# A macaron layer on one core: weights carried in the expert rows, dense rounds and last-batch routing reordered, attention transposes paired

**Trace summary.** One profiled execution on the slowest core, in us unless ns is written; L12 is line 12 of the kernel. 1 busy time (PEld: TensorE's weight loads), 2 busy tenths in 40 slices (PEclk: granted clock), 3 DMA queues, 4 the chain that ended last, 5 costly groups with the idle time before them and its releaser, 6 DMA issues. The chain is left out here.

```text
span 864.2 us, 19687 instructions
## 1 busy us (share of the span) xinstructions
PE 783.8 (91%) x6713; PEld 735.4 (85%) x6713; DVE 611.1 (71%) x1603; ACT 519.0 (60%) x1394; POOL 374.1 (43%) x511
## 2 busy tenths in 40 slices
PE   2996999968999999999999999999999949999955
PEld 2896788957899999999999999999999948888855
DVE  5675344646777888888988888888887834555598
ACT  3552444316777877877878878878878732244210
POOL 3677750337530364454444543643022040346382
PEclk9999899989999999999999999999999979999978
DMA  9570697534910001101100100100000039845561
GB/s 291 206 268 14 214 342 238 172 105 161 360 64 1 26 26 51 36 16 45 44 8 30 51 2 22 50 5 13 1 7 5 2 104 310 233 126 163 210 265 49
DMA packets 86340, 93.67 MB, mean 108 GB/s; under 512 B 6840, under 2 KB 78778, under 8 KB 86050
## 3 DMA queue, kind: packets, MB, share of 16 engines
q1 hardware_dynamic: 76832, 72.17, 26.1%
q0 software_dynamic: 9216, 20.11, 7.2%
q10 hardware_dynamic: 194, 0.14, 0.1%
HBM read 63.78 MB, written 38.14 MB: 118 GB/s over the span
## 5 line engine op out<-in xcount | busy, mean ns | idle before, releaser
L427 POOL DMA_INDIRECT slot_x<-route_xn,route_scatter_at x64 | 63.1, 985 | 169.2 <-DVE route_xn L413 152.1
L2098 ACT ACTIVATE attn_prob<-attn_ps_s,attn_neg_max 128x256 f32<-128x256 f32 x256 | 118.6, 470 | 24.2 <-DVE attn_neg_max L2191 23.7
L2119 ACT ACTIVATE attn_ot_hi<-attn_ps_o,all_bias 128x256 fp32r<-128x256 f32 x128 | 60.5, 472 | 64.6 <-PE attn_ps_o L62 63.3
L2196 DVE TENSOR_TENSOR attn_prob_t_lo<-attn_ps_pt,attn_prob_t_hi 128x512 fp32r<-128x512 f32 x128 | 87.3, 682 | 0.5 <-ACT attn_prob_t_hi L2106 0.5
L2191 DVE TENSOR_REDUCE attn_neg_max<-attn_ps_s 128x2 f32<-128x512 f32 x128 | 86.9, 679 | 0.0
L2217 DVE SCALAR_TENSOR_TENSOR attn_ot_lo<-attn_ps_o,all_bias,attn_ot_hi 128x256 fp32r<-128x256 f32 x128 | 61.3, 479 | 33.3 <-ACT attn_ot_hi L2119 32.0
L2002 PE MATMUL attn_ps_pt<-all_ident,attn_prob 128*128 128x128 f32 x512 | 77.1, 273 | 3.3 <-DVE attn_prob L2212 2.7
L2028 PE MATMUL attn_ps_y<-all_wo_hi,attn_ot_lo 128*128 128x256 f32 x256 | 75.8, 296 | 3.4 <-DVE attn_ot_lo L2217 3.2
L2106 ACT ACTIVATE attn_prob_t_hi<-attn_ps_pt 128x512 fp32r<-128x512 f32 x128 | 76.5, 598 | 0.4 <-PE attn_ps_pt L2002 0.4
L61 PE MATMUL attn_ps_o<-attn_prob_t_lo,attn_vals_hi 128*128 128x256 f32 x256 | 72.4, 283 | 0.0
L62 PE MATMUL attn_ps_o<-attn_prob_t_hi,attn_vals_hi 128*128 128x256 f32 x256 | 72.4, 283 | 0.0
(11 more groups left out here) (376 smaller groups left out, 2646.5 us busy)
## 6 DMA issues: line engine op xcount, KB each, us to landing
routed<-all_zeros SPq DMA_DIRECT2D x4, 2048.0 KB, 19.0
experts_weights<-routed SPq DMA_DIRECT2D x8, 1024.0 KB, 13.5
slot_x<-all_zeros SPq DMA_DIRECT2D x3, 1408.0 KB, 10.7
experts_slot_in<-slot_x SPq DMA_DIRECT2D x16, 264.0 KB, 3.1
ffn_weights<-in_L_ffn_Wg SPq DMA_DIRECT2D x16, 256.0 KB, 4.4
ffn_weights<-in_L_ffn_Wu SPq DMA_DIRECT2D x16, 256.0 KB, 4.8
ffn_weights<-in_L_ffn_Wd SPq DMA_DIRECT2D x16, 256.0 KB, 5.8
slot_y<-ffn_slot_out SPq DMA_DIRECT2D x16, 256.0 KB, 5.3
```

What stands on the lines that cost most here:

```text
L427: pool.indirect_dma_start(self.W["slot_x"], bass.IndirectOffsetOnAxis(ap=self.scatter_at[n][:, jk:jk + 1], axis=0), self.columns.xn[n][:, ...
L2098: op = act.activation(prob[c % 2][:, j, :], ps_s[c % 2][:, j, :], ACT.Exp, bias=neg_max[c % 2][:, j:j + 1], accum_out=row_sum[c % 2][:, j: ...
L2196: dve.tensor_tensor(prob_t[c % 2][1][:, :, :], ps_pt[c % 2][:, :, :], prob_t[c % 2][0][:, :, :].bitcast(F32), ALU.subtract).then_inc(pt_re ...
```

**Starting point.**

- time, median of 3 runs: 867.83 us (864.71 to 868.79)
- profiled execution: its own time, its span: 866.08 us, 864.2 us
- mean granted TensorE clock: 0.978 of full speed
- PE busy, share of the span: 783.8 us, 91%
- DVE / ACT / POOL busy: 611.1 / 519.0 / 374.1 us

**Reference program.**

```python
x = x + 0.5 * ffn(layernorm(x))
x = x + attn(layernorm(x))
x = x + 0.5 * ffn(layernorm(x))

def attn(x):        # 16 query heads, 4 key/value heads, head size 128
    Q, K, V = x @ Wq + bq, x @ Wk + bk, x @ Wv + bv
    a = softmax(Q K^T / sqrt(128))
    return (a V) @ Wo + bo

def ffn(x):         # N = 2048 tokens, 64 experts of width 64, capacity 64, K = 4
    scores = softmax(x @ Wr + router_bias)
    topk_scores, topk_idx = top_k(scores, K)
    w = topk_scores / topk_scores.sum(-1)
    pos = rank of the token within its expert   # a slot is valid if pos < CAP
    y = (silu(xb @ Wg) * (xb @ Wu)) @ Wd        # xb: the tokens of each expert
    out[tok] += y[eid, pos] * (w * valid)
    return out + sum over s of (silu(x @ Sg[s]) * (x @ Su[s])) @ Sd[s]
```

**Change tried.** The routing weights travel in the slot rows (`WIDE` grows from D + 8 to D + 12), and ScalarE multiplies an expert's output row by its weight as it copies it out of PSUM; the sum over four rows at the end is three plain additions, all on VectorE. In the last phase batch 7's transposes, logits and ranks stand at other places of rounds 0 and 1, the second half of each down projection stands one round later, the first batch's transposed columns are made in the attention's last batch (`NEXT`), and the slots of batch 6 are scattered after the attention has ended. In the attention, two heads' transposes stand together at even steps, and queries, scores and exponentials are one head further ahead. In the first phase the dense products of the last two batches stand behind the last ranks. The scale and shift of a layer norm are made with fewer operations on GpSimd.

```diff
-WIDE = D + 2 * K
+WIDE = D + 3 * K
...
     def pool_scale(self, pool, b):
         pool.wait_ge(self.var_ready, at(b + 1))
-        pool.tensor_tensor(self.scale_shift[:, 0, :], self.variance[:, :], self.W["half"][:, :], ALU.pow)
-        pool.drain()
-        pool.tensor_tensor(self.scale_shift[:, 1, :], self.minus_mean[:, :], self.scale_shift[:, 0, :], ALU.mult)
-        pool.drain()
-        pool.tensor_copy(self.norm[:, b, :, :], self.scale_shift[:, :, :]).then_inc(self.scale_ready, 1)
+        pool.tensor_tensor(self.norm[:, b, 0, :], self.variance[:, :], self.W["half"][:, :], ALU.pow).then_inc(self.power, 1)
+        pool.wait_ge(self.power, at(b + 1))
+        pool.tensor_tensor(self.norm[:, b, 1, :], self.minus_mean[:, :], self.norm[:, b, 0, :], ALU.mult).then_inc(self.scale_ready, 1)
...
-            dve.tensor_tensor(self.W["weight"][:, b, :], self.weight_raw[:, :, :].rearrange("p j k -> p (j k)"),
-                              self.kept[:, :], ALU.mult)
+            dve.tensor_tensor(self.columns.xn[n][:, :, D + 2 * K:WIDE], self.weight_raw[:, :, :],
+                              self.kept[:, :].rearrange("p (j k) -> p j k", k=K), ALU.mult).then_inc(self.tags_ready, 1)
...
-            act.activation(self.slot_out[n % self.SLOTS][:, :, :], self.ps_y[n % 2][:, :, :], ACT.Copy).then_inc(self.out_ready, 1)
+            act.wait_ge(self.row_ready, self.at(q + 1))
+            for r in range(self.PAIRS):
+                op = act.activation(self.slot_out[n % self.SLOTS][:, r, :], self.ps_y[n % 2][:, r, :], ACT.Copy,
+                                    scale=self.row[n % self.SLOTS][:, r, 1:2])
+            op.then_inc(self.out_ready, 1)
...
+    DENSE = NB - 2
...
-                    gate_up(b, 0)
+                    if b < DENSE:
+                        gate_up(b, 0)
                     if b + 1 < NB:
                         to_logits(b + 1)
-                    else:
-                        ranks(b)
-                    gate_up(b, 1)
-                    if b + 1 < NB:
-                        ranks(b)
+                    if b < DENSE:
+                        gate_up(b, 1)
+                    ranks(b)
                     if b > 0:
                         table(b - 1)
+                    if 0 < b <= DENSE:
                         down(b - 1)
+                gate_up(DENSE, 0)
+                gate_up(DENSE, 1)
                 table(NB - 1)
-                down(NB - 1)
+                gate_up(DENSE + 1, 0)
+                gate_up(DENSE + 1, 1)
+                down(DENSE)
+                down(DENSE + 1)
...
-        xt = [[m.sb(f"xt{u}{part}", [P, C, S], F32R) for part in ("hi", "lo")] for u in range(2)]
+        xt = [W["xt0"], [m.sb(f"xt1{part}", [P, C, S], F32R) for part in ("hi", "lo")]]
...
                 columns1.pool_scale(pool, LAST)
+                router.pool_dispatch(pool, LAST - 1, 0)
                 router.pool_dispatch(pool, LAST, 1)
                 pool.wait_ge(W["routed_zeroed"], 4 * DMA)
                 experts.pool_steps(pool)
-                for n, b in enumerate(POOLS):
...
-                    pool_combine(pool, W, gathered[b], weight, b, combined_pool)
...
-                def round_(b, u, between=lambda: None):
+                def round_(b, u, between=lambda: None, late=lambda: None):
                     shared.pe_gate_up(pe, b, u, 0)
+                    between()
                     if exists(b + 1):
                         columns.pe_transposes(pe, b + 1, 1 - u)
-                    between()
+                    if b not in (0, EARLY):
+                        shared.pe_down(pe, b - 1, 1)
                     shared.pe_gate_up(pe, b, u, 1)
-                    for half in range(2):
-                        shared.pe_down(pe, b, half)
-
-                columns.pe_transposes(pe, 0, 0)
-                columns1.pe_transposes(pe, LAST, 1)
-                round_(0, 0, lambda: router.pe_logits_t(pe, LAST, 0))
-                router.pe_logits(pe, LAST)
-                round_(1, 1, lambda: router.pe_rank(pe, LAST))
+                    late()
+                    shared.pe_down(pe, b, 0)
+
+                round_(0, 0, lambda: columns1.pe_transposes(pe, LAST, 1), lambda: router.pe_logits_t(pe, LAST, 0))
+                round_(1, 1, lambda: router.pe_logits(pe, LAST), lambda: router.pe_rank(pe, LAST))
...
+    AFTER = {4: (), 5: (0, 1), 6: (2, 3), 7: (4, 5)}
...
                 def routed(b):
-                    dve.drain()
-                    dve.wait_ge(gather_dma[b], DMA)
-                    combine(dve, W, gathered[b], b, combined)
+                    dve.wait_ge(gather_dma[b], DMA)
+                    rows = gathered[b][:, :, :].rearrange("p (j k) d -> p j k d", k=K)
+                    dve.tensor_tensor(sums[:, :, :, :], rows[:, :, 0:2, :], rows[:, :, 2:4, :], ALU.add)
+                    dve.drain()
+                    dve.tensor_tensor(total[:, :, :], sums[:, :, 0, :], sums[:, :, 1, :], ALU.add)
+                    dve.drain()
+                    dve.tensor_tensor(W["x"][:, b, :, :], W["x"][:, b, :, :], total[:, :, :], ALU.add).then_inc(combined, 1)
+                    dve.drain()
...
                 for b in range(EARLY, NB):
-                    round_(b, b % 2, close=lambda: routed(own[b - EARLY]))
-                for b in own[NB - EARLY:]:
+                    round_(b, b % 2, close=lambda: [routed(r) for r in AFTER[b]])
+                shared.dve_add(dve, LAST)
+                for b in range(SUMMED, NB):
                     routed(b)
...
                 columns1.pool_scale(pool, NB - 2)
-                router.pool_dispatch(pool, NB - 2, 0)
-                for n in range(2):
-                    router.rows_sent(pool, n, NB // 2 - n)
...
-                    if exists(i, c + 2):
-                        transposes(i, c + 2)
+                    if c % 2 == 0:
+                        for k in (c + 2, c + 3):
+                            if exists(i, k):
+                                transposes(i, k)
+                    if exists(i, c + 6):
+                        queries(i, c + 6)
                     if exists(i, c + 5):
-                        queries(i, c + 5)
-                    if exists(i, c + 4):
-                        scores(i, c + 4)
+                        scores(i, c + 5)
...
+                    if is_last(i, c) and c % H == NEXT:
+                        pe.wait_ge(next_rows, 1)
+                        pe.wait_ge(router.rank_read, at(NB - 1))
+                        for d in range(C):
+                            for j in range(J):
+                                mm = pe.transpose(ps_prep[:, d * S + j * P:d * S + (j + 1) * P], xn[0][:, j, d:D:C], W["ident"][:, :])
+                        mm.then_inc(next_psum, 1)
```

More of the change, by code:

```diff
@@ L201, in pool_credits @@
         pool.sem_inc(self.scale_ready, CREDIT + self.made)
+        pool.sem_inc(self.power, CREDIT + self.made)
     def act_credits(self, act):
@@ L286, in __init__ @@
         self.weight_raw = m.sb("weight_raw", [P, J, K])
-        self.scatter_at = [m.sb(f"scatter_at{n}", [P, J * K], U32) for n in range(ring)]
+        self.scatter_at = W["scatter_at"]
         self.logits_t_psum, self.logits_psum, self.rank_psum = m.sems("logits_t_psum logits_psum rank_psum")
@@ L308, in act_rows @@
     def act_rows(self, act, b, n):
-        act.activation(self.columns.xn[n][:, :, D + K:WIDE], self.W["row_of"][:, b, :, :], ACT.Copy)
+        act.activation(self.columns.xn[n][:, :, D + K:D + 2 * K], self.W["row_of"][:, b, :, :], ACT.Copy)
     def rows_sent(self, engine, n, before):
@@ L478, in dve_hidden @@
         dve.drain()
-        dve.wait_ge(self.y_psum, at(b))
+        dve.wait_ge(self.down_psum, at(2 * b + half - 1))
         dve.tensor_tensor(self.hidden[:, q, :], self.tanh[half][:, :, :], self.ps_gu[:, q, 1, :], ALU.mult).then_inc(self.hidden_ready, 1)
@@ L529, in __init__ @@
         self.mine = m.sb("mine", [P, PAIRS, K])
-        self.my_rows = m.sb("my_rows", [P, PAIRS, K])
-        self.row = m.sb("row", [P, PAIRS])
+        self.my_rows = m.sb("my_rows", [P, PAIRS, 2, K])
+        self.row = [m.sb(f"row{n}", [P, PAIRS, 2]) for n in range(SLOTS)]
         self.row_at = [m.sb(f"row_at{n}", [P, PAIRS], U32) for n in range(SLOTS)]
@@ L854, in first_ffn_phase @@
         mask = m.sb("mask", [P, J, E], BF16)
-        chosen_rank = m.sb("chosen_rank", [P, J, K, E])
+        slot_t = [m.sb(f"slot_t{n}", [P, PAIRS, C, P]) for n in range(2)]
+        chosen_rank = slot_t[0][:, :, :, :].rearrange("p r c m -> p (r c m)").rearrange("p (j k e) -> p j k e", j=J, k=K)
         rank = m.sb("rank", [P, NB, J * K])
@@ L1559, in last_ffn_phase @@
         xn = [m.sb(f"xn{n}", [P, J, D]) for n in range(2)]
-        xt = [[m.sb(f"xt{u}{part}", [P, C, S], F32R) for part in ("hi", "lo")] for u in range(2)]
-        columns = Columns(m, W, W["norm1"], xn, xt, ps_xt[:, :], norm_made=True)
```

(45 more changed lines are left out.)

149 lines of the change are left out of this document (62 added, 87 removed).

**After the run.** Run time went down by 2.7%.

The changed kernel takes 843.78 us (median of 4 runs, 840.48 to 845.96) against 866.98 us before: a ratio of 0.973, with a 95% interval of 0.9689 to 0.9772. The forecast was 840 us, within 831 to 850.

A forecast was written before the change was run, and what follows sets the result against it. TensorE was taken to bound the attention (busy 99.2 of 100 us) and the experts. Terms of 3.6 + 5 + 2 + 7.5 + 2 + 7.7, nearly 28 us, gave 840 us, range 831 to 850.

The forecast's parts named there:

- The seam: Between attention and last phase: last scatter outside the attention and first columns made ahead let TensorE begin near 703, 7.5 us.
- The tail: Last rounds: plain sums near 2.8 us let TensorE's rounds of 10 us set the pace; end at 856.5, 7.7 us gained.
- Pairs of transposes in the attention: Attention: pairing removes 0.08 us from 64 of 128 heads, about 5 us, less 0.4 and 1 us; 3.6 us.
- No new wait from the longer queue: Attention: added lookahead leaves the buffers' distances alone, so no new wait of size.
- The stall feared at every pair: Attention, other side: exponentials waiting for transposes stall TensorE 0.6 us per pair, 38 us, about 878 us; slower had chance 0.03.
- Dense products moved into the hole of the first phase: First phase: products fill TensorE's 4.06 and 1.4 us waits for expert slots and the half-speed time after; about 5 us.
- GpSimd's scale chain: Ahead of the attention: the shorter chain on GpSimd may return 2 us.
- Rounds 0 to 3 and the expert steps: Last phase: deferred down projection and earlier clock return perhaps 2 us in rounds 0 to 3; expert steps stay 3.01 us.

**Why the prediction was right, and where its terms were wrong.**

The main cause of the measured 23 us (866.98 to 843.78 us; 20.0 us between the two profiled spans) is three places where TensorE had nothing to do. They are the seam between attention and last phase (8.3 us), the tail of dense rounds 4 to 7 (8.6 us), and GpSimd's scale chain with its drain ahead of the attention (3.4 us). Two smaller gains, 0.9 and 1.1 us, cancel against a loss of 2.3 us in the expert steps. The attention, from which the forecast wanted 3.6 us by pairs of transposes, gave nothing. That the forecast of 840 us came within 4 us of the time is in part luck: two of its terms, together 8.6 us, returned 0.9.

- **The seam.** Forecast: GpSimd's last scatter and the first batch's norm and transposes hold the last phase; with both gone TensorE begins 7.5 us sooner. Measured: 8.3 us. With the scatter of batch 6 put back into the attention phase, the gap from the attention's last addition to the first gate product grew from 2.07 to 7.06 us and the kernel took 847.0 us. So 5.0 us belong to the scatter, and 3.3 are left for the columns made ahead, which were not tried alone. Right.
- **The tail.** Forecast: weighted sums, stretched beside GpSimd to 13.77 us where they take 3.75 alone, hold back rounds that TensorE could run in 10 us; 7.7 us to be had. Measured: 8.6 us. With sums of eight operations again, all on VectorE, the tail was 3.7 us longer than with plain sums at a like clock; these sums took 3.3 us instead of the 3.75 of a weighted one, so the share of the weights is somewhat larger. The rest, at most 4.9 us, came from GpSimd's silence and the new order of the rounds together; how it divides wasn't tried. GpSimd's help isn't bad in itself: with three of the plain sums given to it, VectorE's sums stretched by 6.3 us, yet the tail was 1.7 us shorter than with all sums on VectorE at a like clock, because most of the stretches fell into rounds with slack and one sum less stood behind the last round. That kernel took 838.5 us, the least of all.
- **Pairs of transposes in the attention. This step failed.** Forecast: the product behind a group of transposes needs 0.20 instead of 0.12 us, so half the groups save 64 x 0.08, about 5 us, less 1.4. Measured: hardly anything. With single transposes and the long queue the kernel took 844.0 us (843.8 with pairs, on another chip), and its seven later batches of the attention, at the full clock, took 426.5 us against 425.4, so pairs are worth about 1 us. The saved switch is paid back inside the group: four transposes hold the engine 0.35 us and eight 0.79 us, so with the slow product behind it a group of four costs 0.43 us and one of eight 0.87 us.
- **No new wait from the longer queue. This failed too, by 2 us.** Waits of query products on VectorE's low half rose from 3.5 to 9.2 us between 195 and 700 us of the span. With the whole attention in the old order, and all the rest of the change, the kernel took 841.8 us, against 844.0 on the same chip with the long queue and single transposes. The stall feared at every pair, by which the kernel would have taken 878 us, did not come: the transposes waited 0.3 us in all for the probabilities. In the traces, at the same full clock, the new order costs 3.0 us in the first batch and gains 1.3 in the others. That the attention took 511.65 us before and 511.63 after (first key product to last addition) is a sum of this loss, of a gain of 2.0 us by a drain of GpSimd that no longer makes TensorE wait in the first batch, and of differences of the granted clock in the first 30 us; in the old order, with the rest of the change, it took 506.3 us.
- **Dense products moved into the hole of the first phase. This step failed as well.** Forecast: 5 us. Measured: TensorE no longer stands 4.06 us ahead of the first slots, yet their transposes start at 86.89 us where they started at 86.91. The products that fill the hole were taken from the time before it (TensorE was busy 14.9 instead of 17.6 us between 60 and 80 us), and the routing that leads to the slots was hardly sooner: their gathers were issued from 82.21 us instead of 82.42. The second slots are still waited for, until 89.26 instead of 89.47 us. Behind this point the granted clock was 1.00 instead of 0.58 up to 94 us, and of that 0.9 us were left when the moments ahead of the attention were done (173.03 instead of 173.91 us).
- **GpSimd's scale chain.** Forecast: perhaps 2 us. Measured: 3.4 us ahead of the attention, where a drain stood behind eight row gathers. With that drain alone put back, GpSimd's power operation waited 3.5 us and the first key product came 2.6 to 3.5 us later after the variance than in the other profiles; the kernel took 847.7 us on a chip on which the changed kernel was not run. The same chain gained some 2 us more in the attention's first batch, by the traces.
- **Rounds 0 to 3 and the expert steps.** Forecast: 2 us, and an unchanged pace of the steps. Measured: 1.1 us gained and 2.3 us lost. The gain is not a sure one: two of the later traces, in which the granted clock was 0.50 in the first 4 us of the phase and some 0.77 in the next 4, took 43.9 us for rounds 0 to 3 as the kernel before did, though TensorE's waits fell from 1.8 to 0.4 us in them too. The step is still 3.01 us, but ScalarE now waits for the row's weight: three transposes came some 0.3 us late behind slot loads, and behind the last step four scaled copies (1.57 us) hold round 4. That this wait causes the late loads is read from the traces, not shown.

The sum was nearly 28 us and the traces show 20.0: 3.6 us are missing in the attention, 4.1 from the first phase's products and 3.2 in rounds 0 to 3 and the expert steps, against 3.1 more than forecast at the seam, in the tail and by the scale chain.

**What to carry to other kernels.**

Look for the time at which the slowest engine stands still: at a seam of two phases, at the end, and behind a drain; a stretch in which it is 99% busy gains by less work, and a reordering there only if a whole group gets cheaper, which is to be read from group start to the next group's second instruction and not from one gap. A hole that is filled with work from ahead of it gains only if what ended the hole comes sooner too. A stretch that took equally long before and after may hold a gain and a loss: undo a part and look again. When two engines slow each other, count what is left behind the last step of the busiest one before the work is taken from either.

**What the runs showed of the hardware that was not expected.**

- Beside GpSimd, VectorE was stretched where both inputs lay in SBUF: plain additions of 128x512 took 1.60 us instead of 0.69, while an operation of the same size with a PSUM input, which ran at 817.91 us beside a GpSimd addition from 817.54 to 819.93 us, took its usual 0.68. The Trainium skill ("SBUF — State Buffer", SBUF: two separate sides) says that the two engines share a port pair as an exclusive lock, which an operation of VectorE with two SBUF inputs takes against a GpSimd operation that reads SBUF. The trace agrees, with 1.60 against 0.68 us. The lengths fit it too: VectorE's addition of 128x1024 that began at 808.60 us took 3.27 us; GpSimd's addition beside it ran for another 2.18 us, and VectorE's takes 1.22 us alone, 3.40 us in sum.
- A drain of GpSimd, put back ahead of the power operation, stood until 177.6 us, 11.2 us after the last of eight indirect gathers had been issued, though VectorE had read the rows by 172.7 us. Without the drain, in the changed kernel, the next GpSimd operation ran at 173.4 us. In the kernel before, the same drain stood until 177.98 us, 11.4 us after the last issue, and one in the attention's first batch until 231.65 us, 6.55 us after the last issue. What a drain waits for there was not tried.
- Eight fp32 transposes in a row start the next product after 0.79 us, four after 0.35 us: 0.11 us for each further one, and not 0.09.
